# Edge masks of an attention kernel made by one instruction a pass, where there were two halves

## Chip, cores and metric

The kernel runs on 1 core of one Trainium2 chip. The metric is the device time of one execution in microseconds (us), smaller being better.

## What is computed

A graph attention layer with typed edges, after a layer norm and with a residual:

```
h = max(layernorm(x), 0)                    x: 8 x 2048 x 256, adj: 8 x 2048 x 2048 int32
h = einsum('bnd,hde->bhne', h, W)           4 heads of 64
weight[i,j] = sum over t of (adj[i,j] == t+1) * (e_src[t,i] + e_dst[t,j])
weight = leaky_relu(weight, 0.01);  weight = -1e9 where adj == 0
dst = softmax(weight) @ h + bias
out = relu(dst) + h;  out = layernorm over the 64 of a head * gamma + beta
result = x + out, heads side by side
```

The adjacency that is drawn holds only 0 and 1, so one type counts, and the kernel has a quick path for this case and a general one, which a verdict at the end leaves out here.

## The kernel before, in words

A first stage of some 330 us (`rows_block`) makes, for each of 8 batches, h, its scores and for each head a table `uv` of two sets of 130 columns. leaky_relu of a sum is one of two products, by the sign of the sum, so the softmax sums need no exponential for each edge: they are matmuls of 0/1 masks with the two halves of `uv`. `mask` holds the edges with a positive sum, `other` the rest of the edges.

The second stage (`edges_block`, L784 on) takes the rest of the time. A batch has 4 heads, and a head has 4 **passes** (`slots`, u = 0 to 3) of 512 target nodes each: 8 x 4 x 4 = 128 passes. A pass runs over all 2048 source nodes in 16 tiles j. Its engines:

- ScalarE (`compare`, L986) writes `bits` of the next head, one instruction for each j (the sign of s + d), and copies a half of the sums out of PSUM after each pass (`copy_v`, L1000, which waits for `half_used`).
- VectorE runs `turn(b, h, u)` (L1211), a fixed order written by hand. In it `mask_half` (L1100) makes mask = bits AND at, `other_half` (L1110) makes other = mask XOR at, `evacuate` (L1123) takes the sums of pass p - 2 out of PSUM, `fold` (L1136) adds their halves, `check_quarter` (L1116) looks at a quarter of the edges. At the end of each turn stands a part of the last head's normalization: one instruction of 1024 elements in u = 3, a reciprocal and one such in u = 0, two of them and a reciprocal in u = 1 (with `times_gamma` ahead of `evacuate` a third), four in u = 2. Masks are words of four bytes: 2048 words a partition for a pass, in two halves m of 1024, where half m covers tiles 8m to 8m + 7.
- TensorE (`one_pass`, L1058) waits for `evacuated` of pass p - 2, starts its four PSUM banks with one small matmul each (L1065), and for each half waits for `others_done` and issues 64 matmuls (L1071 with `mask`, L1073 with `other`); the last of a half raises `half_used`.
- SP's queue loads tables and scores for later heads (its `head_window`, L926), and in the last head of a batch issues four DMA transposes (`turn_unit`, L785), which fill `at` for the next batch, each as soon as that u's masks and check are done. POOL issues one cast of 512 rows of the adjacency a head (`cast_unit`, L780), when `centre` of the head before is done.

`mask` and `other` have two buffers each, by u % 2, so half m of pass p may be written when TensorE is through with half m of pass p - 2:

```
dve.wait_ge(half_used, freed(halves * p + m, 2 * halves))
```

VectorE, TensorE and ScalarE have a loop over batches (the first batch of VectorE and the first and last of ScalarE and SP stand apart), whose body holds 16 passes. "Turn of the batch loop" is below the place where TensorE goes from the last pass of a batch to the first of the next.

Of the kernel before, what the change touches and what calls it, by code (L numbers as in the profile page):

```python
# [51 lines left out]
def done(n):  # L52

    return n + START + 1


def freed(n, depth):

    return n + START + 1 - depth
# [729 lines left out]
def edges_block(nc, sb, ps, sem, batches, tiles, units, x_rows, adj_rows, out_rows,  # L789
# [14 lines left out]
    slots = tiles // UNIT_TILES  # L804
    heads = batches * HEADS
    passes = heads * slots
    chunks, halves = tiles // 4, 2
    half_tiles = tiles // halves
    COLS = 2 * AUG
    FIRST_BITS = 6  # L810
# [3 lines left out]
    with ExitStack() as s:  # L814
# [51 lines left out]
        def half_words(bytes_of_unit, m):  # L866

            return bytes_of_unit[:, m * half_tiles // 2:(m + 1) * half_tiles // 2, :].bitcast(I32)

        with nc.Block() as block:  # L870
# [214 lines left out]
            def _(dve):  # L1085
# [10 lines left out]
                def take_rho(b):  # L1096
                    nc.vector.tensor_copy(rho_now[:], rho[:, bass.ds(b * tiles, tiles), :]
                                          ).then_inc(rho_ready, 1)

                def mask_half(p, n, q, u, m):  # L1100

                    if u == 0:
                        dve.wait_ge(bits_done, done(chunks * n + chunks // halves * (m + 1) - 1))
                    dve.wait_ge(half_used, freed(halves * p + m, 2 * halves))
                    mine = bits[q][:, m * half_tiles // 2:(m + 1) * half_tiles // 2,
                                   u * 2 * UNIT:(u + 1) * 2 * UNIT].bitcast(I32)
                    nc.vector.tensor_tensor(half_words(mask[u % 2], m), mine, half_words(at[u], m),  # L1107
                                            ALU.bitwise_and).then_inc(masks_done, 1)

                def other_half(p, u, m):  # L1110

                    dve.wait_ge(masks_done, done(halves * p + m))
                    nc.vector.tensor_tensor(half_words(other[u % 2], m), half_words(mask[u % 2], m),  # L1113
                                            half_words(at[u], m), ALU.bitwise_xor).then_inc(others_done, 1)
# [67 lines left out]
                def invert_deviation(n):  # L1182
                    dve.wait_ge(dev_done, done(n))
                    nc.vector.reciprocal(stat[:, 3, :], stat[:, 2, :]).then_inc(rstd_done, 1)
# [7 lines left out]
                def times_gamma(n, b, h):  # L1192
                    dve.wait_ge(scale_done, done(n))
                    nc.vector.tensor_tensor(scaled[:], scaled[:], row_of_head(gamma_b, h), ALU.mult
                                            ).then_inc(gamma_done, 1)
# [15 lines left out]
                def turn(b, h, u):  # L1211

                    first = isinstance(b, int) and b == 0
                    n = HEADS * b + h
                    p, q = slots * n + u, h % 2
                    before = not (first and h == 0)
                    two_before = not (first and h <= 1)  # L1220
                    bg, hg = (b, h) if u >= 2 else (b - (h == 0), (h - 1) % HEADS)
                    ug = (u - 2) % slots
                    if h == 0 and u == 2 and not first:
                        take_rho(b)
                    if first and h == 0 and u == 2:
                        dve.wait_ge(rows_out, 1)
                    if h == 0:
                        dve.wait_ge(at_loaded[u], 16 * done(b))
                    b2, h2 = b - (h <= 1), (h - 2) % HEADS
                    mask_half(p, n, q, u, 0)  # L1230
                    if u == 1 and two_before:
                        times_gamma(n - 2, b2, h2)
                    if u >= 2 or before:
                        evacuate(p - 2, bg, ug, hg)
                    mask_half(p, n, q, u, 1)
                    if first and h == 1 and u == 0:
                        add_first_beta()
                    other_half(p, u, 0)
                    if u >= 2 or before:
                        fold(p - 2, n if u >= 2 else n - 1, ug)  # L1240
                    other_half(p, u, 1)
                    check_quarter(p, u, h)
                    if u == 0 and two_before:
                        invert_deviation(n - 2)
                        scale(n - 2)
                    if u == 1 and two_before:
                        add_to_y(n - 2, b2, h2)
                    if u == 1 and before:
                        invert_sums(n - 1)
                        weigh(n - 1)  # L1250
                    if u == 2 and before:
                        add_bias(n - 1, (h - 1) % HEADS)
                        relu_add_h(n - 1, b - (h == 0), (h - 1) % HEADS)
                        head_sum(n - 1)
                        centre(n - 1)
                    if u == 3 and before:
                        variance(n - 1)
# [11 lines left out]
                n = heads - 1  # L1269
# [257 lines left out]
```

## Time and profile before

| | |
|---|---|
| time, median of 3 runs | 1630.44 us (1627.44 to 1631.15) |
| the profiled execution: its own time / its span | 1633.21 us / 1631.4 us |
| mean granted clock of TensorE, share of 2.4 GHz | 0.920 |
| first stage / second stage | about 0 to 333 us / 333 to 1619 us |

The profile was taken in one further execution. Its span runs from the first to the last instruction; 1.8 us of the execution's own time lie around it. Durations of single instructions are from it. VectorE's instructions overlap a little at their ends in the trace, so what one costs in a row of them is the distance from its start to the next start, not its duration. "issue" as a releaser means that the engine stood idle and the trace shows nothing that it waited for.

### The profile page before, as it was taken

What the parts mean: (1) busy time and instruction counts of PE and PEld (TensorE: products, weight loads), DVE (VectorE), ACT (ScalarE), POOL (GpSimd) and SP (SyncE); (2) the same over time, 40 slices, a digit from 0 to 9 for tenths busy, and PEclk for the clock granted to TensorE, in tenths of its full rate; (3) what the DMA queues carried; (4) which work ended last, traced back from release to release, by engine and by line L of the source; (5) the groups of instructions that cost most, each with busy time, mean ns of one, the idle gap of its engine ahead of it and who ended that gap; (6) DMA issues with size and microseconds to landing.
All of it is one profiled execution on the core that took longest, in us unless ns stands there. A gap on an engine that the chain in (4) does not pass through costs nothing. (4 is left out here: it accounts for less than half of the span.)

```text
span 1631.4 us, 43765 instructions
## 1 busy us (share of the span) xinstructions
PE 1353.5 (83%) x17840; PEld 1194.6 (73%) x17840; DVE 1471.5 (90%) x2519; ACT 1290.7 (79%) x1199; POOL 170.5 (10%) x125
## 2 busy tenths in 40 slices
PE   5988899366988998899799979982999799989980
PEld 3545554166988888888798869882988698878880
DVE  4978889879799999899999989995799999999994
ACT  3878788588798999799889969884799799989800
POOL 0445455500000000000000000000000000000000
PEclk9999999778999999999899989996999899999995
DMA  6899899867597859686967786699686967855001
GB/s 145 224 292 294 268 278 325 279 202 100 136 204 160 242 104 211 148 239 135 200 159 234 156 157 183 182 193 64 183 237 133 181 158 207 167 129 201 28 2 52
DMA packets 219931, 293.45 MB, mean 180 GB/s; under 512 B 147384, under 2 KB 149824, under 8 KB 207168
## 3 DMA queue, kind: packets, MB, share of 16 engines
q1 hardware_dynamic: 215280, 242.39, 50.1%
q0 software_dynamic: 4464, 48.24, 24.4%
q8 instruction: 157, 2.57, 0.6%
q14 instruction: 30, 0.25, 0.0%
HBM read 284.58 MB, written 138.16 MB: 259 GB/s over the span
## 5 line engine op out<-in xcount | busy, mean ns | idle before, releaser
L1071 PE MATMUL m_ps<-uv,mask 128*128 128x130 f16 x8192 | 1025.6, 226 | 76.7 <-DVE other L1113 64.0
L1073 PE MATMUL m_ps<-uv,other 128*128 128x130 f16 x8192 | 1024.7, 227 | 1.1 <-issue 1.0
L993 ACT ACTIVATE bits<-s_row,neg_now 128x2048 int8<-128x2048 f32 x502 | 969.5, 1995 | 9.1 <-DMA s_row<-score_cols 4.1
L1071 PEld LDWEIGHTS m_ps<-uv,mask 128*128 128x128 fp8e4 x8192 | 829.4, 102 | 96.0 <-issue 95.9
L1073 PEld LDWEIGHTS m_ps<-uv,other 128*128 128x128 fp8e4 x8192 | 825.1, 101 | 12.8 <-issue 12.8
L1107 DVE TENSOR_TENSOR mask<-bits,at 128x1024 int32<-128x1024 int32 x256 | 311.1, 1216 | 38.0 <-PE m_ps L1073 37.8
L1113 DVE TENSOR_TENSOR other<-mask,at 128x1024 int32<-128x1024 int32 x256 | 311.3, 1217 | 0.0
L1004 ACT ACTIVATE v_part<-m_ps 128x520 f32<-128x520 f32 x128 | 75.7, 591 | 134.2 <-PE m_ps L1073 134.0
L1130 DVE SCALAR_TENSOR_TENSOR parts<-m_ps,rho_now,v_part 128x130 f32<-128x130 f32 x512 | 144.3, 344 | 38.8 <-ACT v_part L1004 38.8
L561 PE MATMUL h_ps<-wx,normed_t 128*128 128x296 f32 x512 | 150.8, 441 | 29.6 <-DVE score L653 29.6
L1065 PE MATMUL m_ps<-lone,eps_row 1*128 1x260 f16 x512 | 80.8, 278 | 113.5 <-issue 60.8
L384 POOL TENSOR_TENSOR tables<-whole,tables 128x1040 f16<-128x1040 f32 x64 | 143.9, 2250 | 146.5 <-ACT tables L519 146.5
L561 PEld LDWEIGHTS h_ps<-wx,normed_t 128*128 128x128 f32 x512 | 98.0, 202 | 59.7 <-DVE score L653 22.8
L1065 PEld LDWEIGHTS m_ps<-lone,eps_row 1*128 1x128 bf16 x512 | 38.8, 94 | 134.4 <-issue 118.4
L664 DVE TENSOR_TENSOR whole<-haug,uv_exp 128x520 f32<-128x520 f32 x128 | 130.5, 1059 | 0.0
L780 POOL DMA_DIRECT2D edge_pairs<-adj_dram x32 | 16.6, 519 | 1055.1 <-DVE o L1173 1051.4
L1009 ACT ACTIVATE scaled<-o 128x1024 f32<-128x1024 f32 x32 | 33.7, 1055 | 68.1 <-DVE o L1173 68.1
L1120 DVE TENSOR_TENSOR any_edge<-any_edge,at 128x512 int32<-128x512 int32 x128 | 87.4, 683 | 0.0
L519 ACT ACTIVATE tables<-whole 128x1040 f16<-128x1040 f32 x64 | 69.9, 1092 | 16.7 <-DVE whole L664 16.1
L478 ACT ACTIVATE normed<-xt,shift,rstd 128x256 f32<-128x256 f32 x128 | 75.5, 594 | 0.5 <-DVE shift L624 0.5
L636 DVE TENSOR_SCALAR_CACHE_REDUCE normed_t<-t_ps 128x256 f32<-128x256 f32 x128 | 48.2, 412 | 25.6 <-PE t_ps L550 25.4
L487 ACT ACTIVATE haug<-h_ps 128x256 f32<-128x256 f32 x128 | 48.4, 378 | 21.0 <-PE h_ps L561 20.8
(83 smaller groups left out, 818.6 us busy)
## 6 DMA issues: line engine op xcount, KB each, us to landing
uv_rows<-tables SPq DMA_DIRECT2D x32, 1040.0 KB, 8.4
uv<-uv_rows SPq DMA_DIRECT2D x32, 1040.0 KB
edge_pairs<-adj_dram POOLq DMA_DIRECT2D x32, 1024.0 KB, 15.5
s_row<-score_cols SPq DMA_DIRECT2D x32, 1024.0 KB, 8.0
h_rows<-haug SPq DMA_DIRECT2D x8, 2080.0 KB
h_own<-h_rows SPq DMA_DIRECT2D x8, 2080.0 KB, 18.4
xt<-x_dram SPq DMA_DIRECT2D x8, 2048.0 KB, 10.0
out_dram<-y SPq DMA_DIRECT2D x8, 2048.0 KB, 7.5
```

The lines of the kernel that those rows point to most:

```text
L384: nc.gpsimd.tensor_tensor(half_of(r, 1), whole_of(r), half_of(r, 0), ALU.subtract).then_inc(lo_done, 1)
L561: last = nc.tensor.matmul(h_ps[t % 4][:, 0:DIM + PROJ], normed_t[t // 4 % 2][:, k, t % 4 * P:(t % 4 + 1) * P], wx[:, k, :], start=k == 0, ...
L664: nc.vector.tensor_tensor(whole[t // 2 % WHOLES][:, :, t % 2, :].rearrange("p h (k e) -> p h k e", k=2), haug[q][:, t, :, :].unsqueeze(2). ...
L993: one = nc.scalar.activation(of_node(bits[q][:].bitcast(I8), j), s_row[q][:], ACT.Sign, scale=-1.0, bias=neg_now[q][:, j:j + 1])
L1004: nc.scalar.activation(v_part[u % 2][:], m_ps[u % 2][:, :, COLS:2 * COLS], ACT.Copy).then_inc(v_copied, 1)
L1065: nc.tensor.matmul(sums[:, it, 0:2 * COLS], eps_row[:], lone[q][:].rearrange("o k l e -> o (k l e)"), start=True, stop=False)
L1071: nc.tensor.matmul(sums[:, it, 0:COLS], tile_of(mask[u % 2], j, it), uv[q][:, j, 0:COLS], start=False, stop=False)
L1073: last = nc.tensor.matmul(sums[:, it, COLS:2 * COLS], tile_of(other[u % 2], j, it), uv[q][:, j, COLS:2 * COLS], start=False, stop=j == til ...
L1107: nc.vector.tensor_tensor(half_words(mask[u % 2], m), mine, half_words(at[u], m), ALU.bitwise_and).then_inc(masks_done, 1)
L1113: nc.vector.tensor_tensor(half_words(other[u % 2], m), half_words(mask[u % 2], m), half_words(at[u], m), ALU.bitwise_xor).then_inc(others_ ...
L1120: nc.vector.tensor_tensor(any_edge[:], any_edge[:], words, ALU.bitwise_or).then_inc(checked, 1)
L1130: last = nc.vector.scalar_tensor_tensor(out=parts[:, it, :, :].rearrange("p l e -> p (l e)"), in0=sums[:, 0:COLS], scalar=rho_now[:, UNIT_ ...
```

## The change

`halves` becomes 1. Each pass makes its mask with one instruction of 2048 words and `other` with one more; TensorE waits once for both and then issues all 128 matmuls of the pass; `half_used` is raised once, at the end of the pass. The second calls of `mask_half` and `other_half` go. ScalarE's `compare` and SP's waits follow from `halves`: ScalarE waits for `masks_done` once a head instead of twice.

```diff
-    chunks, halves = tiles // 4, 2
+    chunks, halves = tiles // 4, 1
     half_tiles = tiles // halves
...
                     if u >= 2 or before:
                         evacuate(p - 2, bg, ug, hg)
-                    mask_half(p, n, q, u, 1)
                     if first and h == 1 and u == 0:
                         add_first_beta()
                     other_half(p, u, 0)
                     if u >= 2 or before:
                         fold(p - 2, n if u >= 2 else n - 1, ug)
-                    other_half(p, u, 1)
                     check_quarter(p, u, h)
```

VectorE, the turn with u = 1, before (L1107 is the mask, L1194 `times_gamma`, L1130 `evacuate`, L1113 the other mask, L1140 `fold`):

```order
L1107 TENSOR_TENSOR mask<-bits,at 128x1024 [waits half_used]
L1194 TENSOR_TENSOR scaled<-scaled,gamma_b 128x1024 [waits scale_done]
L1130 SCALAR_TENSOR_TENSOR parts<-m_ps,rho_now,v_part 128x130 [waits rho_ready,folded,v_copied]
L1130 SCALAR_TENSOR_TENSOR parts<-m_ps,rho_now,v_part 128x130 x3
L1107 TENSOR_TENSOR mask<-bits,at 128x1024 [waits half_used]
L1113 TENSOR_TENSOR other<-mask,at 128x1024 [waits masks_done]
L1140 TENSOR_TENSOR num<-parts 128x260 [waits evacuated]
L1113 TENSOR_TENSOR other<-mask,at 128x1024 [waits masks_done]
L1120 TENSOR_TENSOR any_edge<-any_edge,at 128x512 [waits checked]
```

VectorE, the same turn with the change:

```order
L1107 TENSOR_TENSOR mask<-bits,at 128x2048 [waits half_used]
L1194 TENSOR_TENSOR scaled<-scaled,gamma_b 128x1024 [waits scale_done]
L1130 SCALAR_TENSOR_TENSOR parts<-m_ps,rho_now,v_part 128x130 [waits rho_ready,folded,v_copied]
L1130 SCALAR_TENSOR_TENSOR parts<-m_ps,rho_now,v_part 128x130 x3
L1113 TENSOR_TENSOR other<-mask,at 128x2048 [waits masks_done]
L1140 TENSOR_TENSOR num<-parts 128x260 [waits evacuated]
L1120 TENSOR_TENSOR any_edge<-any_edge,at 128x512 [waits checked]
```

The mask stands whole ahead of `evacuate`, the other mask whole behind it; `fold` comes after all of `other`, and no longer between its halves.

TensorE, in the middle of a pass, before (L65 is a helper that writes a semaphore):

```order
L1073 MATMUL m_ps<-uv,other 128x130
L65 REGISTER_ALU
L1071 MATMUL m_ps<-uv,mask 128x130 [waits others_done]
L1073 MATMUL m_ps<-uv,other 128x130
L1071 MATMUL m_ps<-uv,mask 128x130
```

With the change this wait is gone, and the only one on the masks stands at the start of a pass, here at the end of one pass and the start of the next:

```order
L1073 MATMUL m_ps<-uv,other 128x130
L65 REGISTER_ALU
L1065 MATMUL m_ps<-lone,eps_row 128x260 [waits evacuated]
L1065 MATMUL m_ps<-lone,eps_row 128x260 x3
L65 REGISTER_ALU
L1071 MATMUL m_ps<-uv,mask 128x130 [waits others_done]
```

TensorE is thus held until the second half too is made, and frees nothing before its 128th matmul.

## Rows read from the trace of the kernel before

**Rows 1.** The page's first part: busy time, share of the span, instructions of each engine.

```profile
PE 1353.5 (83%) x17840; PEld 1194.6 (73%) x17840; DVE 1471.5 (90%) x2519; ACT 1290.7 (79%) x1199; POOL 170.5 (10%) x125
```

**Rows 2.** Groups by line and form: count, busy us, mean ns of one, idle before.

```profile
L1107 DVE TENSOR_TENSOR mask<-bits,at 128x1024 int32<-128x1024 int32 x256 | 311.1, 1216 | 38.0 <-PE m_ps L1073 37.8 <-ACTq L1042 0.2
...
L1208 DVE TENSOR_TENSOR y<-y,beta_b 128x4096 f32<-128x4096 f32 x1 | 4.4, 4412 | 0.0
```

**Rows 3.** Timeline of VectorE, one head: start us, us, instruction.

```profile
906.34 1.22 DVE L1107 TENSOR_TENSOR mask<-bits,at 128x1024 int32<-128x1024 int32 x1
...
908.52 1.22 DVE L1107 TENSOR_TENSOR mask<-bits,at 128x1024 int32<-128x1024 int32 x1
...
909.65 1.22 DVE L1113 TENSOR_TENSOR other<-mask,at 128x1024 int32<-128x1024 int32 x1
...
910.79 0.42 DVE L1140 TENSOR_TENSOR num<-parts 128x260 f32<-128x260 f32 x1
...
921.94 1.22 DVE L1107 TENSOR_TENSOR mask<-bits,at 128x1024 int32<-128x1024 int32 x1
...
943.59 1.22 DVE L1107 TENSOR_TENSOR mask<-bits,at 128x1024 int32<-128x1024 int32 x1
```

**Rows 4.** Timeline of TensorE: first and last instruction of one pass.

```profile
911.02 0.27 PE L1071 MATMUL m_ps<-uv,mask 128*128 128x130 f16 x1 [1.67 <-DVE other L1113]
...
919.94 0.22 PE L1073 MATMUL m_ps<-uv,other 128*128 128x130 f16 x1
```

**Rows 5.** Busy by stretch; after POOL's column the granted clock, DMA share, GB/s.

```profile
908.00:918.00 10.00, 7.58 (x98) 7.32 (x99) 10.00 (x16) 9.88 (x9) 0.16 (x1) 0.83 0.90 95
```

**Rows 6.** Waits of VectorE, whole span: us in total, times, longest us.

```profile
DVE parts L1130 <- ACT v_part L1004: 38.8, 13, 8.5
DVE mask L1107 <- PE m_ps L1073: 37.8, 6, 23.6
```

**Rows 7.** Timeline of VectorE: waits in three batches; [idle before <-releaser].

```profile
413.87 1.22 DVE L1107 TENSOR_TENSOR mask<-bits,at 128x1024 int32<-128x1024 int32 x1 [7.70 <-PE m_ps L1073]
...
418.19 1.13 DVE L1130 SCALAR_TENSOR_TENSOR parts<-m_ps,rho_now,v_part 128x130 f32<-128x130 f32 x4 [3.10 <-ACT v_part L1004]
...
971.61 1.23 DVE L1107 TENSOR_TENSOR mask<-bits,at 128x1024 int32<-128x1024 int32 x1 [2.01 <-PE m_ps L1073]
...
976.07 1.13 DVE L1130 SCALAR_TENSOR_TENSOR parts<-m_ps,rho_now,v_part 128x130 f32<-128x130 f32 x4 [3.23 <-ACT v_part L1004]
...
980.86 0.69 DVE L1120 TENSOR_TENSOR any_edge<-any_edge,at 128x512 int32<-128x512 int32 x1
...
1147.71 1.23 DVE L1107 TENSOR_TENSOR mask<-bits,at 128x1024 int32<-128x1024 int32 x1 [23.57 <-PE m_ps L1073]
```

**Rows 8.** Timeline of TensorE around two turns of its batch loop.

```profile
957.28 0.22 PE L1073 MATMUL m_ps<-uv,other 128*128 128x130 f16 x1
...
965.01 1.02 PE L1065 MATMUL m_ps<-lone,eps_row 1*128 1x260 f16 x4 [7.51 <-issue]
...
975.09 0.22 PE L1073 MATMUL m_ps<-uv,other 128*128 128x130 f16 x1
...
1140.58 0.80 PE L1065 MATMUL m_ps<-lone,eps_row 1*128 1x260 f16 x3 [28.91 <-issue]
```

**Rows 9.** Timeline of SP's queue: the four transposes, two batches.

```profile
922.89 38.13 SPq L785 DMA_TRANSPOSE at<-edge_pairs  x4
...
1075.96 65.02 SPq L785 DMA_TRANSPOSE at<-edge_pairs  x4
```

**Rows 10.** Timeline of POOL: the casts beside those transposes.

```profile
943.97 0.52 POOL L780 DMA_DIRECT2D edge_pairs<-adj_dram  x1 [35.81 <-DVE o L1173]
...
1098.52 0.52 POOL L780 DMA_DIRECT2D edge_pairs<-adj_dram  x1 [35.80 <-DVE o L1173]
```

**Rows 11.** DMA queues, 957 to 958.2 us: packets, MB, share of 16 engines.

```profile
q1 hardware_dynamic: 511, 0.13, 154.1%
q8 instruction: 1, 0.02, 4.6%
```

## Prediction

> **What bounds the kernel now.** I read the busy times first: VectorE is busy 90% of the span, TensorE 83%, ScalarE 79% [rows 1]. That makes VectorE the first suspect, and the timeline of one head says it is right there: turn u = 3 starts at 906.34, the next one at 943.59, 37.25 us for four passes, and between them VectorE waits for nothing [rows 3]. TensorE needs for a pass 9.1 us here (911.02 to 920.16) [rows 4], partly at the lower clock: the 10 us around its start have a granted clock of 0.83 [rows 5], behind a gap in which TensorE waited for the masks. So inside a batch VectorE sets the pace.
>
> It is another matter at the turn of the batch loop. There the waits of VectorE lie: 37.8 us in 6 waits of the mask for TensorE and 38.8 us in 13 waits of `evacuate` for ScalarE's copy [rows 6]; the largest of the first kind is 23.57 us at 1147.71 [rows 7]. One such turn: turn u = 3 of the last head begins at 943.59 [rows 3], TensorE is through with its pass at 957.50, and begins the next batch only at 965.01, with 7.51 us put down to "issue" [rows 8]. In that gap one packet of the instruction queue is among 511 of the transposes' queue [rows 11]. I read it as TensorE waiting for its own instructions, which come by the same DMA engines as the transposes. The Trainium skill says the like on the page "Runtime: NRT & Kernel Launch", section "Instruction fetch mechanics": a taken branch whose target is not in the window makes a DMA fetch of it before execution goes on; the trace agrees as far as those 7.51 us go. After it, VectorE waits for the first half of TensorE's pass (2.01 us, until 971.61) and then for all of it and the copy (3.23 us, until 976.07) [rows 7]. So around a turn the pace is set by a chain: start of u = 3, masks, TensorE's last pass, the gap, TensorE's first pass (to 975.31 [rows 8]), `evacuate`. VectorE is ahead of it and waits.
>
> **Part 1, fewer instructions, inside a batch.** 1024 words take 1.216 us and 4096 take 4.412 us [rows 2], so a word takes 1.040 ns and 2048 words take 2.28 us. Start to start, 1024 words cost 1.14 us (909.65 to 910.79) [rows 3], 0.08 less than the duration; 2048 words then cost 2.20 us, against 2.27 for two halves. A merged pair saves 0.07 us, a pass 0.14 us. For 128 passes that would be 17.9 us. Where VectorE sets the pace it is all gained.
>
> **Part 2, a later start of TensorE.** `evacuate` costs 1.04 us start to start: 906.34 to 908.52 is 2.18 us, of which 1.14 are the mask half [rows 3]. From the start of a turn TensorE is released today after mask half, `evacuate`, mask half, other half: 906.34 to 911.02, 4.68 us [rows 3, 4]. With the change it waits for mask (2.20), `evacuate` (1.04) and other (2.28): 5.5 us instead of 4.5 by the same count, so TensorE starts 1.0 us later after the turn's start. `fold`, which stood between the halves of `other`, goes behind, and does not count in this. The second half was ready later before, but TensorE had 64 matmuls to do meanwhile, so nothing comes back.
>
> Inside a batch this is hidden if masks still come free in time. The tight place is u = 3 to u = 1: the mask of u = 1 now needs the whole pass u = 3 to be done, no longer its first half. Today TensorE ends at 920.16 [rows 4] and the mask starts at 921.94 [rows 3]: 1.8 us. With the change TensorE ends 1.0 us later and the mask would start 0.28 us earlier: 0.5 us is left, and I cost it at nothing. The other turns are longer (u = 1 to u = 3, 21.65 us for two [rows 3]) and have more. ScalarE's second wait for `masks_done` falls away; it hid nothing, and costs nothing. ScalarE's copies come up to 1.0 us later, and the next thing that waits for them, `evacuate` of u = 1, has more than 2 us, since the longer mask stands ahead of it. If this cover is gone, see rival D.
>
> **Part 3, the turns of the batch loop.** There are 7. The saving of four turns (u = 3 and the next batch's 0, 1, 2) only lengthens VectorE's wait and is lost. On top comes a new order at its end: the mask of pass 2 can't start before TensorE is through with pass 0 (975.31). Today at that time half a mask is made, and `check` starts at 980.86 [rows 7]. With the change, a tenth for the signal: mask 975.45, `evacuate` 977.65, other 978.70, `fold` 980.90, `check` 981.25: 0.4 us later, even if TensorE is not late. If it is late by the whole 1.0 us of part 2, `check` is 1.4 us later. Whether that 1.0 us comes through I can't read: the gap ends when the instructions have come, and if these wait for the DMAs (bound below: TensorE's delay hidden in the gap, +0.4) or for TensorE to reach its branch (bound above, +1.4) is open. Below nothing it can't be, since no DMA is removed. I take the middle, 0.95 us, as neither row is nearer.
>
> **The sum.** First batch: its start is bound by TensorE, +1.0 us, and its one long wait (7.70 us at 413.87, then 3.10 at 418.19 [rows 7]) has the same form as a turn, +0.4: +1.4. Six free passes from there to the first turn (u = 1 of head 2 to u = 2 of head 3): -0.8. Seven turns: 7 x 0.95 = +6.6 (2.8 to 9.8). After each turn 12 free passes: 7 x 12 x 0.14 = -11.8. TensorE's last pass of all, which the end waits for: +1.0. Together -3.6 us (-7.4 to -0.4). Against the profiled execution's own 1633.2 us that is 1629.6. The median shown lies 2.8 us below this execution, so I predict a median of **1627 us**, 0.2% less than 1630.44. About 0.2%, 3.3 us, is what a measurement of this kernel can tell from no change; the forecast lies on that edge.
>
> **Rivals.**
>
> A, *a stall of the DMAs goes away.* One turn of the seven is unlike the rest: TensorE's gap is 28.91 us instead of 7.51 [rows 8], and the four transposes take SP's queue 65.02 us instead of 38.13 [rows 9]. In both cases a cast of the adjacency is issued while transposes are under way, 21.1 us after their start in the usual case (943.97 to 922.89) and 22.6 us in the bad one (1098.52 to 1075.96) [rows 9, 10]. So 1.5 us of phase go with 23.57 instead of 2.01 us of waiting [rows 7], 21.6 us. The change moves this very phase: the transposes' start follows TensorE's end (1.0 us later), the cast follows VectorE (0.3 to 0.6 us earlier for each head), so the cast comes some 1.5 us earlier against them. If the bad turn then becomes a usual one: 1627 - 21.6 = 1605 us. For it: the direction of the phase. Against: the cast and the transposes overlap in all turns, and one case shows no rule.
>
> B, *the stall comes in more turns.* The same mechanism on the other side, slower than before: the place is the cast beside the transposes in the last head of a batch, of which there are 6 with a cast. The usual turns move by the same 1.5 us into a phase that no row shows; at each that falls into the bad one 21.6 us are added. It decides from one additional bad turn on: 1627 + 21.6 = 1649 us. For it: several turns are alike, so they would move together. Against: one in 6 is bad now.
>
> C, *the whole saving shows.* If the turns of the loop take nothing back, VectorE's 17.9 us come off: 1612.5 us. Against it stand the waits of [rows 7], in which VectorE is not the one that is late. The Trainium skill, "Vector Engine (DVE) Microarchitecture Reference", section "Measured stream behaviour on trn2", gives about 75 ns for each instruction beside its elements; an estimate with it is 256 x 75 ns = 19.2 us, which is this rival and not my forecast.
>
> D, *the 0.5 us of part 2 are not there.* If TensorE's pass u = 3 runs longer at the lower clock than the 9.1 us of [rows 4], each head waits for what exceeds 0.5 us. With 1.5 us more, about 1.0 us a head over some 27 undisturbed heads: +27 us, 1654 us.
>
> **How the numbers follow.** The forecast, one bad turn as now and a small gain, gets 0.42. A 0.25, C 0.05, B 0.20, D 0.08. Half of the forecast's own range (1623 to 1630) lies past 0.2%, so faster: 0.21 + 0.25 + 0.05 = 0.51; same: 0.19; slower: 0.20 + 0.08 + 0.02 = 0.30. Cases of both signs hold much, so the range must reach from A to B: 1603 to 1651, which leaves out two more bad turns and the larger part of D.
>
> **What would show it.** VectorE's masks: 256 instructions instead of 512, each about 2.28 us, its busy time down by some 18 us in pitch. A head inside a batch: 36.7 us between the masks of u = 3 instead of 37.25. TensorE's first matmul 5.7 us after the start of turn u = 3 instead of 4.68. At the turns: an unbroken wait of the mask until TensorE's pass ends, instead of two waits, and `check` 0.4 to 1.4 us later, counted from the last head's u = 3. The number of TensorE gaps of over 20 us tells the forecast, A and B apart. The prediction is wrong if heads inside a batch do not get shorter by half a microsecond, or if a wait for TensorE appears ahead of the mask of u = 1 in every head.

## The result, and the profile after

The kernel with the change takes 1669.84 us (median of 4 runs, 1656.60 to 1677.78), the kernel before beside it 1628.94 (4 runs, 1616.30 to 1631.15): a ratio of 1.0259, 95% interval 1.0171 to 1.0347. The forecast was 1627 us with a range to 1651; the time lies above it. The profiled execution after took 1656.6 us, its span is 1654.8 us; it is the fastest of the four, and the other three, 9.5 to 21 us longer, left no trace. All ratios and intervals leave out runs over 1.5% above the fastest of their kernel, among them 2 of the 4 of e5 below and 6 of the 31 of the kernel before beside e13 to e16.

The page's first part for the kernel after, in the columns of [rows 1]:

```profile
PE 1359.3 (82%) x17840; PEld 1198.5 (72%) x17840; DVE 1456.4 (88%) x2263; ACT 1291.7 (78%) x1199; POOL 171.2 (10%) x125
```

VectorE has lost 256 instructions and 15.1 us of busy time, and yet the span grew by 23.4 us. The groups of VectorE by line and form (columns as in [rows 2]):

```profile
L1107 DVE TENSOR_TENSOR mask<-bits,at 128x2048 int32<-128x2048 int32 x128 | 292.5, 2285 | 110.8 <-PE m_ps L1073 107.4 <-ACT bits L993 3.3 <-ACTq L1042 0.2
L1113 DVE TENSOR_TENSOR other<-mask,at 128x2048 int32<-128x2048 int32 x128 | 292.1, 2282 | 0.1
```

A whole mask takes 2.28 us, as worked out from [rows 2]. One head inside a batch, VectorE's timeline:

```profile
927.42 2.28 DVE L1107 TENSOR_TENSOR mask<-bits,at 128x2048 int32<-128x2048 int32 x1
...
930.67 2.28 DVE L1113 TENSOR_TENSOR other<-mask,at 128x2048 int32<-128x2048 int32 x1
...
964.13 2.29 DVE L1107 TENSOR_TENSOR mask<-bits,at 128x2048 int32<-128x2048 int32 x1
```

and TensorE's first matmul on these masks:

```profile
933.09 0.22 PE L1071 MATMUL m_ps<-uv,mask 128*128 128x130 f16 x1 [1.60 <-DVE other L1113]
```

The masks of u = 3 are 36.71 us apart (37.25 before [rows 3]), 0.54 less; TensorE starts 5.67 us after the turn's start (4.68 before [rows 3, 4]). Both steps came as forecast. The waits of VectorE and of TensorE (us in total, times, longest), to hold against [rows 6]:

```profile
DVE mask L1107 <- PE m_ps L1073: 107.4, 16, 31.2
...
PE m_ps L1071 <- DVE other L1113: 70.0, 45, 15.9
...
PE m_ps L1065 <- issue: 63.9, 6, 24.0
...
DVE parts L1130 <- ACT v_part L1004: 8.2, 3, 3.9
```

VectorE's wait for ScalarE's copy has nearly gone (38.8 to 8.2 us). Its wait for TensorE ahead of a mask has grown from 37.8 to 107.4 us. VectorE's timeline shows where. Below stand one wait of the first batch, for ScalarE's `bits`, and then one at each of the seven turns of the batch loop; of the 107.4 us, 21.8 lie in the first batch too (7.7 before).

```profile
370.03 2.29 DVE L1107 TENSOR_TENSOR mask<-bits,at 128x2048 int32<-128x2048 int32 x1 [3.30 <-ACT bits L993]
...
527.00 2.29 DVE L1107 TENSOR_TENSOR mask<-bits,at 128x2048 int32<-128x2048 int32 x1 [10.71 <-PE m_ps L1073]
...
681.19 2.29 DVE L1107 TENSOR_TENSOR mask<-bits,at 128x2048 int32<-128x2048 int32 x1 [7.17 <-PE m_ps L1073]
...
842.69 2.29 DVE L1107 TENSOR_TENSOR mask<-bits,at 128x2048 int32<-128x2048 int32 x1 [13.73 <-PE m_ps L1073]
...
1002.89 2.29 DVE L1107 TENSOR_TENSOR mask<-bits,at 128x2048 int32<-128x2048 int32 x1 [13.16 <-PE m_ps L1073]
...
1155.73 2.29 DVE L1107 TENSOR_TENSOR mask<-bits,at 128x2048 int32<-128x2048 int32 x1 [5.08 <-PE m_ps L1073]
...
1334.65 2.29 DVE L1107 TENSOR_TENSOR mask<-bits,at 128x2048 int32<-128x2048 int32 x1 [31.20 <-PE m_ps L1073]
...
1483.64 2.29 DVE L1107 TENSOR_TENSOR mask<-bits,at 128x2048 int32<-128x2048 int32 x1 [1.95 <-PE m_ps L1073]
```

The seven waits at the turns add up to 83.0 us. Before, the same seven places, both kinds of wait together, held 49.9 us: five usual turns of 2.2 to 5.4, the last (without a cast) 1.5, and the bad one of 26.8 [rows 7]. The span divides at the start of the mask of u = 3 in the last head of a batch, called X below. Up to the first X the kernel is 5.9 us later (490.69 against 484.80): its waits there are 29.6 us instead of 22.9, and the 3.30 us at 370.03 are new, as a whole mask needs all 16 tiles of `bits` where half a mask needed eight. From the first X to the seventh (1456.08, before 1428.94) another 21.2 us are lost, in spite of shorter heads; after it 3.7 us come back. Together +23.4 us.

Five of the six turns with a cast have a gap of TensorE of 7.1 to 24.0 us put down to "issue", as in [rows 8]; two of them are:

```profile
515.65 1.02 PE L1065 MATMUL m_ps<-lone,eps_row 1*128 1x260 f16 x4 [11.63 <-issue]
...
1316.68 1.02 PE L1065 MATMUL m_ps<-lone,eps_row 1*128 1x260 f16 x4 [23.95 <-issue]
```

and SP's queue tells why some are long (four transposes, the second number is the time in the queue; 38.13 and 65.02 in [rows 9]):

```profile
943.43 48.77 SPq L785 DMA_TRANSPOSE at<-edge_pairs  x4
...
1106.31 38.11 SPq L785 DMA_TRANSPOSE at<-edge_pairs  x4
...
1257.18 66.79 SPq L785 DMA_TRANSPOSE at<-edge_pairs  x4
```

Usual, mild and bad turns stand in one program: 38.1 us at 1106.31 with a wait of 5.08, 48.8 us at 943.43 with 13.16, 66.8 us at 1257.18 with 31.20. Gaps of TensorE of over 20 us, by which the prediction was to tell its cases apart, are as many as before, one; what is new in this profile are the turns between usual and bad, with waits of 10.71, 13.73 and 13.16.

What ends such a gap can be read from the packets of the instruction queue, q8, each of 16 KB. In the bad turn of the kernel before TensorE is through at 1111.67 and restarts at 1140.58 [rows 8]. The two packets that come in between stand in these two stretches, 1124.9 to 1125.2 and 1137.3 to 1137.5 us:

```profile
q8 instruction: 1, 0.02, 19.2%
...
q8 instruction: 1, 0.02, 37.4%
```

The second one ends 2.0 us ahead of the restart. So it is at all 98 turns of the fourteen profiled kernels that keep TensorE's loop: the restart comes 1.9 to 3.1 us (median 2.0) after the end of the last instruction packet before it, whether the gap is 2.8 us long or 28.9. The gap is a wait for instructions.

### The profile page after: what moved, and what is told of

It is laid out like the page before. It is cut to its first block and busy times, and to the rows that moved or that the text cites. A ratio compares the mean times of both kernels' runs of the same rounds, so it can differ in the third digit from the quotient of the medians.

```text
span 1654.8 us, 42686 instructions
## 1 busy us (share of the span) xinstructions
PE 1359.3 (82%) x17840; PEld 1198.5 (72%) x17840; DVE 1456.4 (88%) x2263; ACT 1291.7 (78%) x1199; POOL 171.2 (10%) x125
## 5 line engine op out<-in xcount | busy, mean ns | idle before, releaser
L1107 DVE TENSOR_TENSOR mask<-bits,at 128x2048 int32<-128x2048 int32 x128 | 292.5, 2285 | 110.8 <-PE m_ps L1073 107.4
L1113 DVE TENSOR_TENSOR other<-mask,at 128x2048 int32<-128x2048 int32 x128 | 292.1, 2282 | 0.1
L1130 DVE SCALAR_TENSOR_TENSOR parts<-m_ps,rho_now,v_part 128x130 f32<-128x130 f32 x512 | 144.5, 345 | 8.2 <-ACT v_part L1004 8.2
L1065 PEld LDWEIGHTS m_ps<-lone,eps_row 1*128 1x128 bf16 x512 | 38.8, 94 | 136.6 <-issue 120.6
L570 PE MATMUL sT_ps<-normed_t,wx 128*40 128x512 f32 x128 | 64.0, 624 | 0.0
```

The costliest lines, as they stand in the source:

```text
L1065: nc.tensor.matmul(sums[:, it, 0:2 * COLS], eps_row[:], lone[q][:].rearrange("o k l e -> o (k l e)"), start=True, stop=False)
L1130: last = nc.vector.scalar_tensor_tensor(out=parts[:, it, :, :].rearrange("p l e -> p (l e)"), in0=sums[:, 0:COLS], scalar=rho_now[:, UNIT_ ...
```

## The experiments

Ratios are to the kernel before, run on the same chip and at the same time (median 1623 to 1626 us there), with 95% intervals. The cast of a batch's last head is issued at X + 0.4 us. "Start" and "end" of transposes and packets are read from the packet records of the DMA queues. Theory P is that the stalls come from the cast that meets the transposes in the DMA engines, theory G that TensorE's late start brings them about, and the rivals L and F are in the expectations. The kernel before scatters itself: 31 of its runs beside e13 to e16 lie from 1608.94 to 1654.41.

### Does the cast beside the transposes cost it? (e1, e2)

The cast of a batch's last head waits until the four transposes have landed; e1 is the kernel before with it, e2 the changed one.

```diff
                     if n < units - CASTS_AHEAD:
+                        if n % HEADS == HEADS - 1:
+                            pool.wait_ge(at_loaded[slots - 1], 16 * done(n // HEADS + 1))
                         cast_unit(...)
```

> The kernel before, with the cast of the last head of each batch held back until the four transposes have landed. Theory P (the stalls at the turns of the batch loop come from a cast that meets transposes in the DMA engines): no gap of TensorE over 5 us at any turn, VectorE's waits at the seven turns fall from 49.9 us to 7 x 1.5 = 11 us (1.45 us is the wait at the turn that has no cast), time 1629 - 39 = 1590 us. Theory L (what costs is that TensorE starts and frees late; the cast is only beside it): the waits of the kernel before stay above 30 us and the time above 1610 us.

> The changed kernel with the same cast held back. Theory P: VectorE's waits at the turns fall from 83 us to 7 x 2 = 14 us, the four transposes of every batch take under 35 us of SP's queue, time 1600 us or less, and the change by itself is then within 0.5% of e1 (between 7 us faster and 3 us slower). Theory L: it stays over 1% slower than e1.

e1: 1606.69 us, 0.9917 (0.9887 to 0.9947). e2: 1602.87 us, 0.9891 (0.9853 to 0.9928). The change, +2.6% as it stands, is within 0.3% of the kernel before when both have the cast out of the way, as theory P had it. The times themselves missed: P expected 1590 us for e1 and at most 1600 for e2. In e1 the four transposes take 31.7 us of SP's queue at the turn that was the bad one, instead of 65.0, and TensorE's restart there is

```profile
1118.39 0.60 PE L1067 MATMUL m_ps<-lone,eps_row 1*128 1x260 f16 x4 [3.39 <-issue]
```

a gap of 3.4 us instead of 28.9 (and of 7.5 in usual turns). So the cast makes even a usual gap 4 us longer, and the bad one 25. Little of the 4 us comes back as time, which is the miss of e1: its waits at the seven turns are 29.3 us, where 11 were expected. TensorE restarts 4 us earlier, but then stands still once more inside its first pass, 1.9 to 3.3 us at each of the six turns, and goes on 1.3 to 1.5 us after another packet of the instruction queue. A usual turn goes from X to X in 153.3 to 154.1 us in e1 and in 151.4 to 154.7 in the kernel before; the bad one took 176.1. What e1 gains is in the main the bad turn. In e2 the waits at the turns are 31.8 us, where 14 were expected; there the cast comes ahead of TensorE's end at two turns, whose gaps are 6.0 and 7.1 us.

### Does TensorE's branch cost it? (e3, e4, e9, e10)

TensorE's batch loop is unrolled, so that nothing is branched to; e4 has this and the late cast; e9 is the kernel before with both; e10 has both, mask whole and other mask in halves.

```diff
-                with pe.Fori(0, batches) as b:
+                for b in range(batches):
```

> The changed kernel with TensorE's loop over batches unrolled, so that it never branches back; casts as before. If the gap at a turn is a wait for instructions behind a branch, the usual gap shrinks from 7 us to under 3 us even with the cast, and the time falls by some 7 x 4 = 28 us, the rest of the stalls (a cast in step with transposes) staying. If the gap has nothing to do with the branch, gap and time stay within 10 us of the changed kernel.

> The changed kernel with both edits. Theory P: VectorE waits under 2 us at every turn; 1580 to 1592 us. Theory L: over 1600 us.

> The kernel before with both edits of e4 (cast held back, TensorE's loop unrolled). With neither stall at the turns the change should show its instructions: e4 took 0.9716 of before. If the saving of 0.14 us a pass shows in nearly all of 128 passes less 2 us for later starts, this takes 16 us more than e4, 0.981 to 0.983 of before. If the late start costs something in every head even so, it is at or below e4's 0.972.

> Both edits of e4, mask made by one instruction of 2048 words, other still by two halves and TensorE served and freeing by halves: 128 instructions fewer than e9, TensorE started 0.1 us earlier than in e9 and 1.1 us earlier than in e4. Instructions alone: 8 us less than e9. Theory G (late get) says that the early start is worth something only where stalls are; then this lies between e9 and e4, 0.972 to 0.978 of before.

e3: 1585.39 us, 0.9770 (0.9694 to 0.9845). e4: 1572.22 us, 0.9716 (0.9654 to 0.9777). e9: 1579.34 us, 0.9738 (0.9700 to 0.9776). e10: 1577.06 us, 0.9719 (0.9681 to 0.9757). In all four no gap ahead of a new batch is left. Unrolling gave more than the 28 us that were expected of e3 (74 us against e5, the changed kernel run again), and e4 came out under its 1580 to 1592 us. With the gap goes a slow pass behind it: the first pass of a batch takes 10.2 to 10.8 us in the kernel before, at a mean granted clock of 0.73 to 0.84 of 2.4 GHz, so in part at 1.2, and 8.2 us in e9, at 1.00. e9 missed on the low side as well (0.981 to 0.983 expected): it takes 7 us more than e4 and not 16. e10 takes 2.3 us less than e9, where its instructions alone were to give 8. In e3 the transposes still stall at three turns, and VectorE waits for them itself:

```profile
1265.23 2.29 DVE L1107 TENSOR_TENSOR mask<-bits,at 128x2048 int32<-128x2048 int32 x1 [9.73 <-DMA at<-edge_pairs]
```

In e4 VectorE's groups of the mask and of `evacuate` (the column behind the bar of the means is the idle time ahead):

```profile
L1109 DVE TENSOR_TENSOR mask<-bits,at 128x2048 int32<-128x2048 int32 x128 | 292.3, 2284 | 27.1 <-PE m_ps L1075 23.6 <-ACT bits L995 3.3 <-ACTq L1044 0.2
...
L1132 DVE SCALAR_TENSOR_TENSOR parts<-m_ps,rho_now,v_part 128x130 f32<-128x130 f32 x512 | 144.2, 343 | 8.3 <-ACT v_part L1006 8.3
```

and in e9:

```profile
L1109 DVE TENSOR_TENSOR mask<-bits,at 128x1024 int32<-128x1024 int32 x256 | 311.8, 1219 | 9.0 <-PE m_ps L1075 8.9 <-ACTq L1044 0.2
...
L1132 DVE SCALAR_TENSOR_TENSOR parts<-m_ps,rho_now,v_part 128x130 f32<-128x130 f32 x512 | 144.6, 347 | 18.4 <-ACT v_part L1006 18.4
```

e4 has no wait at any turn; what is left lies in the first batch and in a few waits of 0.7 us ahead of the mask of u = 1. Here the change itself is to be read: VectorE's last `evacuate` is at 1534.90 in e4, at 1544.07 in e9, 9.2 us earlier. That is 17.9 us of saved instructions (part 1), less 8.0 us of more waits in the rows above (18.1 more for the masks, 10.1 less for ScalarE's copy), to within 0.7; 5.3 of the 8.0 lie in the first batch, 2.7 are those small waits. e4 is the fastest kernel of this study, 2.8% under the kernel before; only 0.2% of it is the change, and the intervals of e4 and e9 overlap.

### Which part of the change does it? (e5, e6, e7, e8, e16)

e5 is the changed kernel once more. The others are the kernel before with one part of the change:

```diff
e6, VectorE's operations in the places of the change, still by halves:
                     mask_half(p, n, q, u, 0)
+                    mask_half(p, n, q, u, 1)
...
                         evacuate(p - 2, bg, ug, hg)
-                    mask_half(p, n, q, u, 1)
...
                     other_half(p, u, 0)
+                    other_half(p, u, 1)
                         fold(p - 2, n if u >= 2 else n - 1, ug)
-                    other_half(p, u, 1)
e7, TensorE:
+                    wait_apart(pe, others_done, done(halves * p + halves - 1), pe_passed)
                     for m in range(halves):
-                        wait_apart(pe, others_done, done(halves * p + m), pe_passed)
e8, both halves wait for the whole pass:
-                    dve.wait_ge(half_used, freed(halves * p + m, 2 * halves))
+                    dve.wait_ge(half_used, freed(halves * p + halves - 1, 2 * halves))
e16, mask_whole makes 2048 words at once:
-                    mask_half(p, n, q, u, 0)
+                    mask_whole(p, n, q, u)
...
-                    mask_half(p, n, q, u, 1)
```

> The changed kernel once more, unedited, beside the next three on one chip and with more runs. Theory P and theory L alike: slower than before by 1.7 to 3.5%, as first measured (ratio 1.026). A spread of tens of us between its runs would show that its stalls are not the same in every run.

> The kernel before with its half masks in the places of the change (both halves of mask ahead of evacuate, both halves of other behind it), TensorE still served and freeing by halves. TensorE starts as early as before (4.6 us after the turn). If it is the order on VectorE that costs, this is as slow as the change (1.02 or more). If it is that TensorE gets a pass late (theory G), it is within 0.5% of before.

> The kernel before, with VectorE untouched, and TensorE waiting for both halves of other at the start of a pass (it starts 1.5 us later in a turn than before, and still frees by halves). Theory G (the late start moves TensorE's end, and with it the loads, the transposes and the instruction fetch, against the casts): 1.01 to 1.035, most of the change's loss. Rival (the late free costs): within 0.5% of before.

> The kernel before, with TensorE served by halves but each half mask waiting for the whole pass two before to be done. Theory G: within 0.7% of before, with 0.4 us more at each of the seven turns (3 us). Rival (the late free costs): 1.01 or more, with waits of the mask for TensorE in many heads.

> The kernel before with the mask made by one instruction (128 fewer instructions), others still by halves, TensorE started by the first half; cast and loop as before. Half of the saving of heads inside a batch (0.07 us for 90 passes, 6 us), little lost at the turns: P: 0.993 to 1.000, with one or two bad turns as before; if the whole mask's late freeing is what makes turns bad, over 1.005.

e5: 1.0139 (1.0024 to 1.0255) from two of its four runs, which go from 1631.76 to 1663.26 (median 1659.04, 2.0% above the kernel before beside it); 1.017 to 1.035 had been expected, and the spread says that the stalls are not the same in every run. e6: 0.9984 (0.9937 to 1.0030). e7: 1.0207 (1.0151 to 1.0262). e8: 0.9992 (0.9952 to 1.0032). e16: 0.9996 (0.9955 to 1.0037). One part alone brings a loss as large as the change's: e7, in which VectorE does what it did and TensorE merely starts once the second half is made too. The parts don't simply add up, since e7 saves no instructions, and starts TensorE 1.5 us later where the change does so by 1.0; order, late freeing and the whole mask cost nothing that these runs can tell. VectorE's two longest waits in e7:

```profile
689.71 1.23 DVE L1107 TENSOR_TENSOR mask<-bits,at 128x1024 int32<-128x1024 int32 x1 [18.77 <-DMA at<-edge_pairs]
...
862.64 1.23 DVE L1107 TENSOR_TENSOR mask<-bits,at 128x1024 int32<-128x1024 int32 x1 [23.31 <-PE m_ps L1073]
```

The first is put down to the transposes themselves, the second to TensorE behind a gap of 27.4 us: the two faces of one stall, in turns whose transposes take 62 to 65 us of SP's queue.

### By the cast's phase, or by TensorE's late branch? (e11 to e15)

e11 is e7 with the late cast of e1. e12 is the kernel before with the cast 1.3 us earlier (it waits for `summed` and not for `centred`). In e13 (the changed kernel), e14 (e7) and e15 (before) only the cast is moved, by 2.2 us in e13 and 3.3 us in e14 and e15, so that it comes between the third transpose and the fourth:

```diff
-                    if n > 0:
+                    if n % HEADS == HEADS - 1:
+                        pool.wait_ge(masks_done, done(halves * slots * (n + 1) - 1))
+                    elif n > 0:
                         pool.wait_ge(centred, done(n - 1))
```

> e7 (VectorE untouched, TensorE waits for both halves) with the cast held back as in e1. Theory P with G (the late get costs only through the meeting of cast and transposes): within 0.5% of e1, 0.988 to 0.997 of before, against e7's 1.021. If the late get costs by itself, over 1.005.

> The kernel before, with only the cast in the last head of a batch issued 1.26 us earlier (it waits for the sum of the head before, not for its centring). Nothing is computed otherwise. If the phase between cast and transposes decides, the time moves by over 0.7% either way (towards the change's 1.014 to 1.026 if earlier is the bad side). If only TensorE's late start matters, within 0.5% of before.

> The changed kernel; only the cast of a batch's last head is issued some 2.3 us later (once the masks of its own u = 3 are made), behind the third and ahead of the fourth transpose. Theory P (phase of the cast against the third transpose): no turn with a TensorE gap of over 12 us, the transposes take 36 to 40 us in SP's queue in all turns, VectorE waits 4 to 8 us for the mask at each; 0.985 to 0.997 of the kernel before. Theory F (TensorE's late branch beside the cast): gaps of 10 us and more stay in most turns, 1.01 to 1.03.

> The kernel before with TensorE waiting for both halves of others (which alone gave 1.021), and the cast of the last head some 2.3 us later. P: no bad turn, 0.995 to 1.003, as with the cast behind all transposes (1.0006). F: 1.01 to 1.025, bad turns stay.

> The kernel before, only the cast of the last head some 2.3 us later. P: all six turns alike, no transposes over 45 us, 0.988 to 0.996. F: as before, with one or two bad turns, 0.997 to 1.004.

e11: 1.0006 (0.9977 to 1.0035). It was to be 0.997 at most and missed that. e12: 0.9981 (0.9939 to 1.0022), a miss too, as a move of over 0.7% was expected if the phase decides. Its profile is of the slowest of its ten runs (1646.85 us, median 1618.86): in it five casts come when 1.98 to 2.20 transposes are through, two of these turns still have transposes until X + 30 and X + 31, and the sixth comes at 2.59 and lasts until X + 52. e13: 1615.30 us, 0.9943 (0.9907 to 0.9979). e14: 1.0058 (1.0020 to 1.0097). e15: 1613.31 us, 0.9957 (0.9934 to 0.9981).

The changed kernel gets its 2.6% back by a cast 2.2 us later. VectorE's shortest and longest wait at e13's six turns with a cast:

```profile
1135.98 2.29 DVE L1109 TENSOR_TENSOR mask<-bits,at 128x2048 int32<-128x2048 int32 x1 [4.80 <-PE m_ps L1075]
...
1292.36 2.29 DVE L1109 TENSOR_TENSOR mask<-bits,at 128x2048 int32<-128x2048 int32 x1 [8.71 <-PE m_ps L1075]
```

and two of its sets of transposes in SP's queue:

```profile
930.22 38.43 SPq L785 DMA_TRANSPOSE at<-edge_pairs  x4
...
1086.49 38.27 SPq L785 DMA_TRANSPOSE at<-edge_pairs  x4
```

No set takes over 39 us, and no wait is over 8.71 us where the same program with its earlier cast had 31.2. The profiles also say how much of the change's loss are stalls: the changed kernel's span is 41.9 us above e13's, the kernel before's 23.0 above e15's, so stalls make 18.9 of the +23.4 us, and 4.5 are left without them. The phase theory expected 0.985 to 0.997 for e13, and 0.988 to 0.996 for e15; both hold. For e14 it expected up to 1.003, and 1.0058 is a little more: no bad turn is left (gaps of 5.8 to 8.3 us), so the stall is explained, but the late start costs by itself 1.0% beside e15 by the ratios, 1.3% by the medians (1634.23 and 1613.31). So it does in e11 beside e1 (0.9 and 1.0%). In e11 that is partly a second meeting: where the transposes landed early, the cast was issued 1.7 us ahead of TensorE's end and its instructions came behind it. POOL's casts at two turns of e11,

```profile
965.48 0.52 POOL L780 DMA_DIRECT2D edge_pairs<-adj_dram  x1 [49.09 <-issue]
...
1123.94 0.52 POOL L780 DMA_DIRECT2D edge_pairs<-adj_dram  x1 [50.74 <-issue]
```

and TensorE's restart at the same two:

```profile
975.74 1.02 PE L1067 MATMUL m_ps<-lone,eps_row 1*128 1x260 f16 x4 [8.53 <-issue]
...
1125.80 0.60 PE L1067 MATMUL m_ps<-lone,eps_row 1*128 1x260 f16 x4 [3.35 <-issue]
```

8.5 us of gap with the cast 1.7 us ahead of TensorE's end (967.21), 3.35 us with the cast 1.5 us behind it (1122.45).

What the two states of a turn are can be seen in the DMA views. The changed kernel, its bad turn: first 5 us in which transposes run alone (packets, MB, mean GB/s; q1 carries the transposes, q0 the cast), then 14.1 us with both:

```profile
DMA packets 3976, 1.02 MB, mean 203 GB/s; under 512 B 3976, under 2 KB 3976, under 8 KB 3976
q1 hardware_dynamic: 3976, 1.02, 110.2%
...
DMA packets 1802, 0.90 MB, mean 64 GB/s; under 512 B 1775, under 2 KB 1775, under 8 KB 1775
q1 hardware_dynamic: 1774, 0.45, 106.1%
q0 software_dynamic: 28, 0.44, 33.4%
```

In the first stretch 3976 packets of 256 B pass in 5 us. In the second, of nearly three times the length, 1774 pass, and 28 packets of the cast: 64 GB/s for both. e13, a turn of the same program with the later cast: 7.1 us from the cast's first packets on, then 9 us:

```profile
DMA packets 679, 0.94 MB, mean 132 GB/s; under 512 B 631, under 2 KB 631, under 8 KB 631
q0 software_dynamic: 48, 0.79, 103.6%
q1 hardware_dynamic: 631, 0.15, 10.1%
...
DMA packets 4168, 1.43 MB, mean 159 GB/s; under 512 B 4139, under 2 KB 4139, under 8 KB 4139
q1 hardware_dynamic: 4134, 1.14, 76.4%
q0 software_dynamic: 32, 0.26, 27.3%
```

Here 48 packets of the cast start in three waves of 16 (2.43 us a packet: 103.6% of 16 engines in 7.1 us), 132 GB/s, and then the fourth transpose passes nearly whole. In the bad turn its packets come singly at first, at 1281.61, 1284.05, 1286.49 and 1288.93, and they hold up the transposes: beside the first one still some 350 packets start, in its first half microsecond, and then hardly any. In 2.2 us beside the second, 1284.1 to 1286.3, all that starts is this:

```profile
DMA packets 11, 0.00 MB, mean 1 GB/s; under 512 B 11, under 2 KB 11, under 8 KB 11
q1 hardware_dynamic: 11, 0.00, 131.6%
```

Eleven packets of the transposes, in a time in which over 1700 pass when they are alone. The 64 packets of a cast are under way for 9.8 to 10.7 us at e13's six turns, and for 37.8 us in the bad turn of the changed kernel. I read this as a cast that sits on one or some engines while the transposes, whose packets go over all 16 in step, wait for those; the trace doesn't say which engine took a packet, so this much of it is not shown. The Trainium skill, "DMA: Bandwidth & Descriptors", section "Queues, rings and completion order", says that each DMA engine takes turns between its queues at the grain of a packet; the trace agrees so far as 16 KB packets of one queue stand in time between 256 B packets of the other, at 2.4 us each.

This was counted over the eight profiles in which the cast is at its usual place (before, after, e3, e5, e6, e7, e8, e16: 48 turns), by how many transposes were through when the cast's first packet came. One profile stands for each kernel. Three through, or nearly (2.95 or more): 24 turns, all transposes end by X + 25.9. Two to 2.36: 9 turns, end by X + 22 to 33. In the midst of the third's later half (2.54 to 2.87): 15 turns, 14 of which end at X + 31 to X + 48. Kernels whose TensorE starts late (after, e5, e7) are in the bad band in 10 of 18 turns, those with branch and early start (before, e6, e8, e16) in 4 of 24. In e13, e14 and e15 all 18 turns are at 2.99 or 3.00, and end by X + 20.2 to 21.8.

## Why the prediction was wrong

**The failed step** is part 3, the price of a turn of the batch loop, with the sum's "one bad turn as now". Part 3 took 0.95 us for a turn and 1.4 as the most; the sum let all stalls stand as they were. From X to X the mean of the six turns with a cast grew by 3.5 us (21.2 / 6), and that with 12 x 0.14 us saved: 5.2 us a turn. Half of it, 2.6 us, is what the change costs a turn where nothing stalls (e13 against e15); the late start by itself takes 1.3 of such a turn in e14. The other 2.6 are stalls of the cast and the transposes: in the profile after the bad turn is worse than any before (31.20 us), and three turns stall mildly (10.71, 13.73, 13.16).

It is rival B's mechanism, the cast beside the transposes in more turns, with 0.20. It did not come as B had it, in steps of 21.6 us from one additional bad turn on: the profile has one gap of over 20 us, as the forecast had, and the stalls came in all sizes. That B's 1649 us is nearer to 1669.84 than the forecast's 1627 is in part luck. The profile of e5, the changed kernel again (1662.98 us), has two long waits, 27.58 and 22.41 us.

A, the way down, got a little more than B, and for the wrong reason. It took the bad turn to be the one in which the cast comes late after the transposes' start in SP's queue (22.6 us against 21.1 [rows 9, 10]). The turn at 790.63 of the same trace has 22.6 as well, with 42.3 us in the queue and waits of 3.7 us; and in the changed kernel all six turns have 19.1 to 21.1, the bad one 21.1. The shift was forecast rightly in this measure (1.3 us in the mean, "some 1.5"), but it doesn't tell bad turns from usual ones. By their packets the transposes start only 0.4 us later against X, and the cast is issued at X + 0.4 as before. How many transposes are through when the cast comes does tell, though not sharply below the band: of e12's five early casts three turns were usual and two mild.

**Part 1** held: 2.28 us an instruction, 36.71 us a head (36.7 forecast), and e4 against e9 shows 17.9 less two named losses.

**Part 2** held inside a batch: TensorE starts at 5.67 us (5.7 forecast), and the mask of u = 1 waits 0.5 to 0.65 us in four heads only, so rival D is out. As a cost at the turns it was too small even without stalls: e13 and e15 have the cast at the same place (first packets at X + 4.7 to 5.2), and a turn with its three heads takes 154.70 us in e13 and 153.79 in e15 (X to X, mean of six). With the same 1.7 us saved that is 2.6 us a turn, against 0.95 taken and 1.4 as the bound. TensorE ends 0.7 us later in them, and its gap is 1.0 us longer (7.5 and 6.5); the gap was costed at nothing more, "Below nothing it can't be", and had no price above.

**The first batch** missed a term. 1.4 us were forecast; its waits grew by 6.7 us in the profile after, 4.1 in e13 against e15, 5.3 in e4 against e9. The wait of the whole mask for all of `bits`, 3.3 us at 370.03, was not in the working at all.

**In sum**, where the stalls are taken away the change is worth next to nothing: 0.9943 and 0.9957 with the cast 2.2 or 3.3 us later (but the medians, run side by side, are 1615.30 with the change and 1613.31 without, 0.1% the other way), 0.9891 and 0.9917 with the late cast, 0.9716 and 0.9738 with both edits. No pair is further apart than its intervals allow, so these runs don't confirm the -3.6 us of the sum; without stalls its size was not far off, but not for its reasons, since the turns and the first batch cost more there than forecast. Of the 41 us that the change lost in the medians the larger part are stalls; in the profiles they are 18.9 of 23.4.

**What stays open.** Why a late start of TensorE makes the third transpose meet the cast more often. In the profile after the first packets of the transposes come at X - 10.1 us (median) instead of X - 10.5, and so end later against the cast; that it is so since heads are shorter is likely and not shown. But in e7 they start at X - 10.6 and it has three turns in the band all the same. There the third transpose starts between X - 0.2 and X + 0.9, before between X - 0.1 and X + 1.3. What spreads it wasn't separated. The 1% that the late start costs without stalls (e14, e11) is seen in the first batch (3.4 us later to the first X in e14 than in e15) and at the turns (1.3 us each), not taken apart further; e14's profile is of its fastest run, and what its other runs take on top, some 9 us in the median, left no trace. Nor is it known how often bad turns come in the runs that were not profiled.

## What to carry to other kernels

A small move of one engine's release can cost far more than its instructions save, if it shifts two DMA streams against each other; where one turn in seven already shows such a stall, count it as a band of phases that others can fall into, and look how near they are. Put a wait between the two transfers, and take away the branch whose instructions come beside them: here the wait alone was worth 0.8% (e1), both together 2.6% (e9), and the merged masks at most 0.2% on top. And when halves become a whole, list for each consumer what the first half did not yet need.

## What the runs showed of the hardware

- Four transposes take 29.7 to 33.5 us in SP's queue alone (e1, e2, e4, e9 to e11), 37 to 41 with a cast that comes between the third and the fourth (e13 to e15), and up to 70.9 with one that comes in the third (66.8 in the changed kernel, 70.9 in e12). The same transfers, the same bytes.
- A packet of 16 KB of a casting DMA mostly takes 2.43 us. While a single one is under way in the stalls of the changed kernel, and one was before it, 11 to 17 packets of 256 B of the transposes start, against 3976 in 5 us when they are alone.
- TensorE's restart after the taken branch takes 2.8 to 3.6 us when no cast is under way (e1, and the seventh turn of every kernel with the loop), 4.7 to 11.6 beside a cast, 22.8 to 28.9 in the worst stalls, and there is no gap when the loop is unrolled (e3, e4, e9, e10). It comes 1.9 to 3.1 us after the end of a 16 KB packet of the instruction queue. The Trainium skill, "Runtime: NRT & Kernel Launch", section "Instruction fetch mechanics", calls such a branch a fetch stall; those packets and e4 agree, and the gaps above give it its sizes.
